# Other step orders on all engines of a fused decoder layer, and the first x tile loaded ahead of the FFN weights

**Trace summary.** One profiled execution on the slowest core, in us unless ns is written; L12 is line 12 of the kernel. 1 busy time (PEld: TensorE's weight loads), 2 busy tenths in 40 slices (PEclk: granted clock), 3 DMA queues, 4 the chain that ended last, 5 costly groups with the idle time before them and its releaser, 6 DMA issues.

```text
span 847.4 us, 17285 instructions
## 1 busy us (share of the span) xinstructions
PE 621.0 (73%) x6178; PEld 426.9 (50%) x6178; DVE 556.7 (66%) x1586; ACT 492.0 (58%) x855; POOL 346.7 (41%) x502
## 2 busy tenths in 40 slices
PE   4777868787878888887878888888775755777800
PEld 3535343444436465656464646465554444777700
DVE  3857777675868687777778686858483445544356
ACT  2464545454465675757676767676755635455546
POOL 5301042323225253636463636263514245343456
PEclk9988879798987899999999898999987967799965
DMA  5922301012040605241424242432413352678464
GB/s 131 341 96 86 138 15 65 25 56 75 5 134 6 191 14 167 69 160 66 140 73 132 73 132 76 129 128 71 148 48 91 107 186 70 257 269 286 140 189 120
DMA packets 63555, 99.68 MB, mean 118 GB/s; under 512 B 5896, under 2 KB 54160, under 8 KB 57456
## 3 DMA queue, kind: packets, MB, share of 16 engines
q1 hardware_dynamic: 57328, 88.35, 31.7%
q0 software_dynamic: 4544, 9.58, 3.2%
q10 hardware_dynamic: 1600, 0.66, 0.5%
HBM read 58.79 MB, written 38.99 MB: 115 GB/s over the span
## 4 chain that ended last, share of the span: by engine, by line
PE 40%; DVE 35%; DMA 8%; issue 7%; ACT 6%; POOL 2%; SPq 2%; DVEq 0%; POOLq 0%; ACTq 0%
DVE nmx L1154 9%; PE U L1773 9%; PE Y L1563 5%; PE R L1748 5%; DMA xg<-rows_dram 4%; DVE x_nmx L1255 4%; PE R L1495 3%; PE X L1659 2%; PE U L1671 2%; PE R L1524 2%; ACT probs L971 2%; PE X L1462 2%; PE X L1641 1%; PE X L1622 1%; ACT xqT_s L927 1%
## 5 line engine op out<-in xcount | busy, mean ns | idle before, releaser
L1154 DVE TENSOR_REDUCE nmx<-R 128x4 f32<-128x1024 f32 x128 | 155.8, 1218 | 53.4 <-PE R L1495 53.1
L971 ACT ACTIVATE probs<-R 128x1024 f32<-128x1024 f32 x128 | 131.2, 1025 | 42.6 <-PE R L1524 41.5
L901 POOL DMA_INDIRECT y_dram<-y_rows,xg x78 | 75.5, 968 | 99.8 <-DVE y_rows L1353 86.9
L837 POOL TENSOR_TENSOR cross_rs<-cross_ve,minus_half 128x2 f32<-128x2 f32 x16 | 11.6, 723 | 170.2 <-DVE cross_ve L1198 170.2
L1563 PE MATMUL Y<-probs,v_sb 128*32 128x256 f32 x1024 | 76.9, 424 | 2.0 <-ACT probs L971 2.0
L1524 PE MATMUL R<-qT_s,kT_s 64*128 64x256 bf16 x512 | 54.1, 292 | 19.8 <-ACT probs L971 14.5
L883 POOL TENSOR_TENSOR h_lo<-h_full,h_hi 128x512 fp32r<-128x512 f32 x46 | 58.5, 1276 | 23.7 <-ACT h_hi L1045 23.4
L1495 PE MATMUL R<-kT_s,qT_s 64*128 64x256 bf16 x512 | 54.9, 292 | 15.2 <-DVE nmx L1154 15.1
L1748 PE MATMUL R<-xh,wb 128*128 128x256 f32 x248 | 63.8, 331 | 2.8 <-DVE xl L1345 1.5
L1255 DVE TENSOR_REDUCE x_nmx<-X 128x16 f32<-128x1024 f32 x32 | 39.2, 1224 | 30.8 <-PE X L1641 30.8
L1773 PE MATMUL U<-wb,h_hi 128*128 128x256 f32 x248 | 50.9, 338 | 8.7 <-issue 7.9
(11 more groups left out here) (248 smaller groups left out, 1600.5 us busy)
## 6 DMA issues: line engine op xcount, KB each, us to landing
wb<-w_table SPq DMA_DIRECT2D x39, 1024.0 KB, 6.0
rows_dram<-blank SPq DMA_DIRECT2D x17, 1088.0 KB, 8.6
w_table<-wb SPq DMA_DIRECT2D x8, 1024.0 KB, 6.0
xg<-rows_dram SPq DMA_DIRECT2D x39, 136.0 KB, 5.8
h_full<-in_L_ffn_w_dram SPq DMA_DIRECT2D x16, 256.0 KB, 4.6
x_sb<-in_x_dram SPq DMA_DIRECT2D x16, 128.0 KB, 2.3
out_dram<-x_probs SPq DMA_DIRECT2D x16, 128.0 KB, 1.8
wb<-y_dram SPq DMA_DIRECT2D x2, 896.0 KB, 7.6
```

Source lines behind the costliest of these rows:

```text
L901: pool.indirect_dma_start(out=y_dram[:, :], out_offset=bass.IndirectOffsetOnAxis(ap=xg[:, j % XSLOT, c, D:D + 1].bitcast(U32), axis=0), in ...
L971: nc.scalar.activation(probs[:, q % 2, 1024 * (n % 2):1024 * (n % 2) + 1024], R[:, 2:4, :].rearrange("p a n -> p (a n)"), ACT.Exp, scale=S ...
L1154: nc.vector.tensor_reduce(nmx[:, c, :, 2 * hg:2 * hg + 2], R[:, 0:2, :].rearrange("p a (g s) -> p a g s", g=2), AX.X, ALU.max, negate=True ...
```

**Starting point.**

- time, median of 3 runs: 845.16 us (839.7 to 847.15)
- the profiled execution: time, span: 849.11 us, 847.4 us
- busy: TensorE, VectorE, ScalarE, GpSimd: 621.0, 556.7, 492.0, 346.7 us
- chain that ended last, shares of the span: TensorE 40%, VectorE 35%, DMA 8%, issue 7%, ScalarE 6%
- its largest lines: VectorE score maxima L1154 9%, TensorE down matmuls L1773 9%, TensorE values L1563 5%
- DMA, mean over the span: 118 GB/s
- TensorE granted clock, mean of the span: 0.867

**Reference program.**

```python
# x: (16, 256, 128), ctx: (16, 64, 128), all float32
x = layernorm(x + self_attn(x))        # 16 heads of 8; weights replaced by mean|W| * sign(W); softmax over 256 keys
x = layernorm(x + cross_attn(x, ctx))  # 16 heads of 8; softmax over 64 keys
x = layernorm(x + moe_ffn(x))          # 8 experts, 128 -> 512 -> 128

def moe_ffn(x):
    probs = softmax(x @ router_w.T)
    top_w, top_i = top_k(probs, 2); top_w = softmax(top_w)
    y_e = (silu(x @ w1[e].T) @ w2[e].T) * expert_scale[e]
    return sum over the two chosen experts e of top_w * y_e
```

**Modification.** The lists of steps of all five engines are put in another order; the steps themselves, their waits and their operands stay as they are. In the queue of transfers the first x tile goes ahead of the first four FFN weight tiles. In the loop many steps move from the head of an iteration to the end of the one before (`stack_q`, `pick`, `maximum_x` on VectorE, the first `exp` on TensorE), and some change places inside it: the second tile's `finish` and the second maximum on VectorE, `values_x` and the fifth `exp` on TensorE, `bias_x` and the second `send` on GpSimd, the x load and the tile fetches in the transfer queue. The start and the end of the lists change alike. The instructions and bytes are the same.

```diff
         def order_sp(step):
-            step("prepare_ffn")(0), step("load")(0), step("prepare_ffn")(1), step("load")(1), step("prepare_ffn")(2)
-            step("prepare_ffn")(3), step("prepare_ffn")(4), step("prepare_ffn")(5), step("prepare_ffn")(6)
...
-            for i in range(4, 15):
-                coming, next_, pre, new, mid, old, last, gone = aged(step, i)
-                tile_m1 = tiled(step, i + 1)
-                tile = tiled(step, i)
-                tile(1, "fetch_rows"), blanking(step, i - 2), new("load_ctx"), new("split_max"), tile_m1(0, "fetch")
-                mid("split_max_x"), load_later(step, i + 2), tile_m1(0, "fetch_rows"), tile_m1(1, "fetch")
...
-            step("fetch_rows")(18), step("blank_rows")(14), step("fetch")(19), step("split_max")(15)
-            step("split_max_x")(14), step("fetch_rows")(19), step("load_ctx")(15), step("fetch")(20)
...
+            step("load")(0)
+            step("prepare_ffn")(0), step("prepare_ffn")(1), step("load")(1), step("prepare_ffn")(2)
...
+            for i in range(4, 15):
...
+                mid("split_max"), old("split_max_x"), tile(0, "fetch"), load_later(step, i), tile(0, "fetch_rows")
+                tile(1, "fetch"), tile(1, "fetch_rows"), blanking(step, i - 1), new("load_ctx")
...
+            step("fetch_rows")(17), step("fetch")(18), step("fetch_rows")(18), step("split_max")(15)
+            step("blank_rows")(15), step("fetch")(19), step("split_max_x")(14), step("load_ctx")(15)
...
         def order_pool(step):
...
-                mid("norm_self"), tile(0, "silu", 0), old("route_weights"), tile(0, "silu", 1), old("place")
-                tile(1, "silu", 0), blanking(step, i - 1), tile(1, "silu", 1), tile(0, "send"), tile(1, "send")
-                pre("bias_x"), mid("norm_cross"), next_("split_q"), next_("split_k")
+                tile(0, "silu", 0), old("route_weights"), tile(0, "silu", 1), blanking(step, i - 1), old("place")
+                tile(1, "silu", 0), tile(1, "silu", 1), tile(0, "send"), pre("bias_x"), mid("norm_cross")
+                next_("split_q"), next_("split_k"), tile(1, "send"), new("norm_self")
...
         def order_act(step):
...
-                old("stack_xq"), mid("exp", 0), tile_1(0, "finish"), mid("exp", 1), old("split_max_x")
+                old("stack_xq"), mid("exp", 0), mid("exp", 1), tile_1(0, "finish"), old("split_max_x")
                 mid("exp", 2), tile_1(1, "finish"), mid("exp", 3), old("exp_x", 0), old("exp_x", 1)
-                old("collect_x"), mid("exp", 4), mid("transpose_ctx"), pre("project_x"), mid("exp", 5)
-                mid("exp", 6), old("transpose_x2"), mid("exp", 7), pre("split_q"), old("route"), mid("collect")
-                tile(0, "turn"), pre("split_k"), old("route_top"), mid("transpose_y"), tile(1, "turn")
-                mid("stack_context"), tile(0, "silu", 0), tile(0, "silu", 1), mid("transpose_x1"), new("split_max")
+                old("collect_x"), mid("exp", 4), pre("project_x"), mid("exp", 5), mid("transpose_ctx")
+                mid("exp", 6), pre("split_k"), old("transpose_x2"), mid("exp", 7), pre("split_q"), mid("collect")
+                old("route"), tile(0, "turn"), mid("stack_context"), tile(1, "turn"), mid("transpose_y")
+                old("route_top"), tile(0, "silu", 0), tile(0, "silu", 1), new("split_max"), mid("transpose_x1")
                 tile(1, "silu", 0), tile(1, "silu", 1), pre("stack_k")
...
         def order_dve(step):
...
-                new("stack_q"), last("pick"), old("maximum_x", 0), old("maximum_x", 1), old("split_max_x")
-                tile_1(0, "finish"), new("maximum", 0), tile_1(1, "finish"), new("maximum", 1), new("maximum", 2)
-                new("maximum", 3), new("maximum", 4), old("normalize_x"), old("norm_cross"), pre("project_qk")
-                mid("context"), old("scale_cross"), pre("project_v"), new("maximum", 5), mid("split_context")
-                old("route"), new("maximum", 6), old("route_top"), tile(0, "turn"), mid("normalize")
-                new("maximum", 7), new("split_max"), mid("project_out"), mid("norm_self"), tile(1, "turn")
-                mid("scale_self"), old("route_weights"), old("place"), mid("project_q"), mid("split_xq")
+                old("split_max_x"), tile_1(0, "finish"), new("maximum", 0), new("maximum", 1), tile_1(1, "finish")
+                new("maximum", 2), new("maximum", 3), new("maximum", 4), old("normalize_x"), old("norm_cross")
+                pre("project_qk"), mid("context"), old("scale_cross"), pre("project_v"), new("maximum", 5)
+                mid("split_context"), old("route"), new("maximum", 6), old("route_top"), tile(0, "turn")
+                mid("normalize"), new("maximum", 7), new("split_max"), mid("project_out"), mid("norm_self")
+                tile(1, "turn"), mid("scale_self"), old("route_weights"), old("place"), mid("project_q")
+                mid("split_xq"), old("pick"), pre("stack_q"), mid("maximum_x", 0), mid("maximum_x", 1)
...
             for j in range(TAIL[0], NT + 5):
-                tail(step, j - 5)("finish"), tail(step, j - 2)("turn"), tail(step, j - 3)("silu", 0)
-                tail(step, j - 3)("silu", 1)
-            for b in range(-5, B):
-                last_of(step, b + 2)("shift_ffn"), last_of(step, b + 5)("mix"), last_of(step, b + 4)("norm_ffn")
+                tail(step, j - 4)("silu", 0), tail(step, j - 3)("turn"), tail(step, j - 4)("silu", 1)
+                tail(step, j - 5)("finish")
+            for b in range(-7, B):
+                last_of(step, b + 5)("norm_ffn"), last_of(step, b + 4)("shift_ffn"), last_of(step, b + 7)("mix")
...
         def order_pe(step):
...
-                mid("exp", 0), old("maximum_x", 1), mid("exp", 1), new("maximum", 0), mid("exp", 2)
-                old("split_max_x"), tile_1(1, "down"), new("maximum", 1), mid("exp", 3), mid("values", 0)
-                old("exp_x", 0), new("maximum", 2), mid("values", 1), old("exp_x", 1), mid("exp", 4)
-                new("maximum", 3), old("values_x", 0), old("values_x", 1), mid("transpose_ctx"), new("maximum", 4)
-                old("normalize_x"), pre("project_x"), mid("exp", 5), pre("project_qk"), mid("exp", 6)
-                mid("context"), pre("project_v"), new("maximum", 5), mid("exp", 7), old("transpose_x2")
-                mid("values", 2), old("route"), new("maximum", 6), mid("values", 3), tile(0, "turn")
-                mid("normalize"), mid("stack_context"), new("maximum", 7), tile(1, "turn"), mid("transpose_y")
-                mid("project_out"), pre("warm_up", 0), new("split_max"), tile(0, "up", 0), pre("warm_up", 1)
-                pre("warm_down", 0), tile(0, "up", 1), tile(1, "up", 0), mid("transpose_x1"), tile(1, "up", 1)
-                old("rank"), mid("project_q"), pre("stack_k"), pre("warm_down", 1), pre("stack_q"), mid("stack_xq")
-                tile(0, "down"), mid("maximum_x", 0)
+                old("maximum_x", 1), mid("exp", 1), new("maximum", 0), mid("exp", 2), old("split_max_x")
+                tile_1(1, "down"), new("maximum", 1), mid("exp", 3), mid("values", 0), old("exp_x", 0)
+                new("maximum", 2), mid("values", 1), old("exp_x", 1), old("values_x", 0), new("maximum", 3)
+                old("values_x", 1), new("maximum", 4), mid("exp", 4), old("normalize_x"), pre("project_x")
+                mid("exp", 5), mid("transpose_ctx"), pre("project_qk"), mid("exp", 6), mid("context")
+                pre("project_v"), new("maximum", 5), mid("exp", 7), old("transpose_x2"), mid("values", 2)
+                old("route"), new("maximum", 6), mid("values", 3), tile(0, "turn"), mid("normalize")
+                new("maximum", 7), pre("warm_down", 0), mid("stack_context"), tile(1, "turn"), mid("transpose_y")
+                mid("project_out"), new("split_max"), tile(0, "up", 0), pre("warm_up", 0), pre("warm_down", 1)
+                pre("warm_up", 1), tile(0, "up", 1), tile(1, "up", 0), mid("transpose_x1"), tile(1, "up", 1)
+                old("rank"), mid("project_q"), pre("stack_k"), pre("stack_q"), mid("stack_xq"), tile(0, "down")
+                mid("maximum_x", 0), new("exp", 0)
...
```

More of the change, by code:

```diff
@@ L360, in order_pool @@
+            step("blank_rows")(1), step("load")(3), step("split_max_x")(0), step("prepare_ffn")(13)
+            step("prepare_ffn")(15), step("blank_rows")(2), step("load_ctx")(2)
             for i in range(4, 15):
@@ new lines, in order_sp, with order_pool @@
+            step("fetch")(21), step("fetch")(22), step("split_max_x")(15), step("fetch_rows")(21)
+            step("fetch_rows")(22)
+            for j in range(TAIL[0] - 6, NT):
+                tail(step, j + 6)("fetch"), tail(step, j + 6)("fetch_rows")
+            for b in range(16, B + 19):
+                last_of(step, b - 16)("gather"), last_of(step, b - 19)("scale_ffn")
+        def order_pool(step):
+            step("split_k")(0), step("split_q")(0), step("bias_x")(0), step("split_k")(1), step("blank_rows")(0)
```

(107 more changed lines are left out.)

231 lines of the change are left out of this document (83 added, 148 removed).

**Forecast.** No single unit was taken to bound the kernel: TensorE is busy 621.0 of 847.4 us, VectorE 556.7, and the chain hops between them. Sum: 845 - 4 (start) - 4 (loop) - 2 (end) = 835 us, 823 to 848 in 8 of 10 cases.

**After the run.** The kernel now needs 2.2% more time.

The changed kernel takes 864.69 us (median of 4 executions, 862.77 to 865.17) beside 845.02 us of the kernel before; the ratio is 1.022 with a 95% interval of 1.0186 to 1.0254. The profiled execution took 865.17 us, its span 863.1 us. So the prediction of 835 us (823 to 848) missed, and on the other side.

The account below looks back on a forecast made before the run.

Parts of the forecast that it names:

- The start, forecast as 4 us gained: Start: first x tile loaded ahead of four FFN weight transfers shortens a 7.99 us wait; 4 us counted.
- The loop, forecast as 4 us gained: Steady loop: VectorE's second maximum goes before the second tile's finishing add; a third of a microsecond in about 11 iterations, 4 us.
- Most of the diff is a rotation, worth nothing.: Steady loop: steps leave the head of an iteration for the tail of the one before; worth nothing.
- The prediction's own rule: Whole kernel: an order matters only where a step stands in its queue behind one that isn't ready; no size given.
- The end, forecast as 2 us gained: Last iterations: batch 15's row of maxima goes ahead of a weight fetch, 2.21 us possible instead of 4.69; 2 us.
- The way to the other side that the prediction named: Loop: next x load behind a weight fetch, late by 1.5 us in 11 iterations, about 852 us; no separate chance.

**Why the prediction was wrong.**

**The main cause.** In ScalarE's loop list the changed kernel copies the collected attention values ahead of the router's exponentials. The copy waits for TensorE's last value matmuls, so the exponentials, whose inputs are ready, come late; VectorE waits for them (6.7 us in all instead of 1.3), its next operations then run beside GpSimd's and stretch, and in VectorE's list the normalization of the self-attention stands behind the router's steps, and with it the output projection, the next queries and the next maxima. On the chain that ended last the reciprocal follows the copy and the exponentials for 10 of the 16 batches in the changed kernel and for none in the kernel before. With ScalarE's loop list put back from the seventh attention exponential on, and nothing else, the changed kernel took 855.5 instead of 864.7 us, and this way was left for one batch. The kernel before with that one swap alone took 853.0 instead of 847.2 us. With the late part of ScalarE's loop list and the start and end lists all put back, the changed kernel took 844.4 us, a ratio of 0.999 (0.9954 to 1.0026) to the kernel before. So the rest of the loss, 11.1 us by the medians and 9.2 by the profiled executions, went with the start and end lists: 4.2 us up to batch 0, 2.7 behind batch 13, and 2.3 between, in loops with the same lists.

**The start, forecast as 4 us gained, lost about 4.** The prediction said that the first x, loaded ahead of the weights, ends the first wait sooner, or hands it to the binarized weights. The x did come sooner: its transposes began at 5.68 instead of 12.78 us. But VectorE waits for eight transfers of biases and scales ahead of its first step, and the last of them landed at 18.1 us (at about 17.8 us in the kernel before), so the first queries and keys got their biases at 18.72 us instead of 18.39. The wait for x had hidden another that ended only 0.6 us before that step began, and no more than this was to be had. Then a weight part on VectorE waited 5.14 us for ScalarE, whose own part stands behind the copy of the keys in its new list, and VectorE's copy of the queries stands behind that weight part: it began at 28.77 us instead of 25.72, 3 of the 4 us lost. The first transfer of maxima began at 48.98 us, against 45.02 us before and 43.92 us with the start and end lists and ScalarE's late loop list put back. The failing step: I took the wait at the head of the chain as the gain, without asking what ends next in the other engines' lists once it is gone. Which of those steps costs how much is read from the trace and was not tried one by one.

**The loop, forecast as 4 us gained by taking the second maximum ahead of the finishing add.** The add's wait did shrink, from 41.1 to 12.4 us, and the wait ahead of the maxima rose by 20.1 us, from 53.4 to 73.5. VectorE only waited in another place, since TensorE had not yet made the scores. With that order kept, and ScalarE's late list, start and end put back, the time was that of the kernel before, with 70.7 us of waiting ahead of the maxima. The forecast also took all 31 adds for the second tile's: only 7 of them are second tiles in the loop, with 19.4 of the 41.1 us, and there the wait went to nothing. The idle time of one instruction was counted as if nothing else would end last.

**"Most of the diff is a rotation, worth nothing."** No run took the rotation back by itself, but the kernel that kept it, with ScalarE's late loop list and the start and end lists put back, took 844.4 us against 847.2 of the kernel before. The sentence hid the swap beside it: I read ScalarE's list for what moved by much, and the costly move was two neighbours changing places, a term that the sum put at nothing without a reason and that cost 5.8 us by itself in the kernel before. The prediction's own rule, that an order matters where a step stands behind one that isn't ready, was right, and it was not applied to this list.

**The end, forecast as 2 us gained.** The transfer of batch 15's maxima took 2.19 us instead of 4.69, as forecast. But it began at 660.26 us instead of 642.97, 17.3 us later, when the kernel lagged by about 14 us: the new lists make these maxima later. The kernel with the old start and end lists had the slow transfer again (4.76 us) and ended 9.2 us sooner than the one that differed from it only in these. Nor are the instructions quite the same: the new end list of ScalarE has a router exponential between two activations of the FFN, and ScalarE loaded its tables 30 times instead of 28, 1.28 us each; the two extra loads, at 690.5 and 692.0 us, stand on the changed kernel's chain. They were not tried by themselves.

**The way to the other side that the prediction named, x loads behind a weight fetch,** gave 852 us, and the loads did get slower (median 4.9 instead of 2.3 us to landing). But TensorE's waits in the loop list none for x, and the kernel that kept the changed transfer queue in its loop, with ScalarE's late loop list and the start and end lists put back, took 844.4 us. So it wasn't that.

**What stays open.** Between batches 6 and 13, where two tiles are done per iteration, the period was 40.4 us before, 41.0 in the changed kernel, and also 41.0 with ScalarE's list put back and 40.5 with the start and end put back as well, though those two have the same loop lists. That half microsecond per iteration isn't explained by an order. It goes with the granted clock: 0.93 in the two profiles with 40.4 and 40.5 us, 0.92 in the two with 41.0. The clock moved between batches 2 and 6 as well. With ScalarE's late loop list put back that stretch took 7.7 us less (155.2 instead of 162.9), and 6.6 of these are shorter busy time of TensorE for the same matmuls (120.1 instead of 126.6 us) at a mean clock of 0.90 instead of 0.84; its idle time fell by 1.1 us. So in these two profiles most of what the list costs there shows as a lower clock, and less of it as waiting. Whether the waits brought the clock down isn't shown. Whether the earlier casts of k on ScalarE cost anything beside the swap is open too.

**What to carry to other kernels.**

In a kernel whose engines run fixed lists, look first at neighbours that change places on an engine that seems idle (ScalarE was busy 58% here): a step whose input is ready must not stand behind one that waits, if a busier engine waits for it. Price a wait that goes away by what ends last next, in every list that it passes through: 28.7 us less waiting at one VectorE instruction came back as 20.1 us at another. And lists are ordered in pairs: with four engines' loop lists put back but not the transfer queue's the kernel took 935.7 us, 10.7% more than the kernel before and 8.2% more than the changed one, because maxima stood in the queue behind a blanking that GpSimd does late.

**What the runs showed of the hardware.**

I had not expected that a delay on ScalarE makes VectorE's own operations longer. In the run with the one swap in the kernel before, VectorE's timeline has

```profile
465.90 0.33 DVE L1287 TENSOR_TENSOR gate_p<-gate_e,gate_rs 128x16 f32<-128x16 f32 x1
...
467.04 0.57 DVE L1295 TENSOR_TENSOR top_d<-top_v 128x2 f32<-128x2 f32 x1
```

and GpSimd's

```profile
465.52 0.67 POOL L653 TENSOR_TENSOR qs<-q_rem,qs 128x256 bf16<-128x256 f32 x1
...
466.93 0.67 POOL L657 TENSOR_TENSOR k_rem<-qk_sb,ks 128x256 f32<-128x256 f32 x1 [0.73 <-ACT ks L949]
```

In the kernel before the same two operations begin while GpSimd is between two of its own:

```profile
461.09 0.17 DVE L1287 TENSOR_TENSOR gate_p<-gate_e,gate_rs 128x16 f32<-128x16 f32 x1
...
462.08 0.14 DVE L1295 TENSOR_TENSOR top_d<-top_v 128x2 f32<-128x2 f32 x1
```

and GpSimd's timeline

```profile
461.17 0.67 POOL L653 TENSOR_TENSOR qs<-q_rem,qs 128x256 bf16<-128x256 f32 x1
462.25 0.67 POOL L657 TENSOR_TENSOR k_rem<-qk_sb,ks 128x256 f32<-128x256 f32 x1 [0.41 <-ACT ks L949]
```

Where one of these two VectorE operations starts inside a GpSimd one, it ends with it: the difference at 467.04 + 0.57 = 467.61 us, GpSimd's subtraction at 466.93 + 0.67 = 467.60 us; it takes 0.57 us instead of 0.14. The Trainium skill, "SBUF — State Buffer", section "Who interferes with whom", says that a VectorE instruction with two SBUF inputs contends with a GpSimd instruction that reads SBUF, that one with at most one SBUF input doesn't outside the two-port modes, which it says casts can enter, and that the contention is an exclusive lock. By that rule an operation of two inputs that starts second stretches to the end of GpSimd's, and the trace agrees: in the changed kernel the difference of two SBUF columns (L1296) started inside a GpSimd instruction in 13 of its 16 instances, took 540 ns on average there and ended within 0.02 us of it, and took 143 ns in the other 3. The reciprocal of one input (L1286) took 164 ns inside and 162 ns outside. A single input is no safety by itself: a cast of 128x4 elements (topf_all) took 1.25 and 1.26 us in two of its 16 instances in the kernel before, both inside a GpSimd instruction, and about 0.16 us in the others.
